# One tile of four weighed in three float32r products of split operands, and four token slots in combine

## The diff under test

Of each group of four tiles, tile 2 is no longer weighed in float32. ScalarE rounds its `hv` (128x128) and its exponentials (128x1024) to float32r; GpSimd takes what remains of `hv`, VectorE what remains of the exponentials; TensorE then adds three float32r products (high by high, high by low, low by high) to the sum, for both halves of 512 columns. This takes the place of a weighing at step 1 of the next group, three steps behind the scores of tile 2; tiles 0 and 1 are weighed two steps behind their scores, tile 3 one step. The semaphore `weighed` still counts four per group, the last of them for the split tile. In combine the token slots become four.

```diff
--- before.py
+++ after.py
@@ -302,6 +302,7 @@
     LEAD = GROUPS + 1
     UPPER = P // 2
     SET = GROUPS // 2
+    SPLIT = 2
     TILES = BLOCKS * GROUPS
     PIECE = 2 * P
     assert GROUPS * P == M and BLOCKS % 2 == 0 and CHUNKS == GROUP and KR <= UPPER and SET * P == BANK
@@ -318,6 +319,9 @@
         hv_tiles = [sb(f"hv_tiles{i}", [P, GROUP * P]) for i in range(2)]
         g_half = [sb(f"g_half{i}", [P, P, SET], F32R) for i in range(2)]
         probs = [sb(f"probs{i}", [P, M]) for i in range(GROUP)]
+        hv_high = [sb(f"hv_high{i}", [P, P], F32R) for i in range(2)]
+        hv_low = [sb(f"hv_low{i}", [P, P], F32R) for i in range(2)]
+        p_high, p_low = sb("p_high", [P, M], F32R), sb("p_low", [P, M], F32R)
         pair_sum = sb("pair_sum", [P, M])
         sums = [sb(f"sums{i}", [P, M]) for i in range(2)]
         x_res = [sb(f"x_res{i}", [P, M]) for i in range(2)]
@@ -339,6 +343,8 @@
         y_stored = [p.sem(f"y_stored{i}") for i in range(2)]
         scored, exped, weighed = p.sem("scored"), p.sem("exped"), p.sem("weighed")
         paired, summed = p.sem("paired"), p.sem("summed")
+        hv_rounded, hv_split = p.sem("hv_rounded"), p.sem("hv_split")
+        p_rounded, p_split = p.sem("p_rounded"), p.sem("p_split")
         side_full, side_free = p.sem("side_full"), p.sem("side_free")
         shift_step = p.sem("shift_step")
         total_full, total_copied = p.sem("total_full"), p.sem("total_copied")
@@ -368,6 +374,9 @@
         def has_passed(k, block):
 
             return not isinstance(k, int) or k >= block
+
+        def split_columns(slot):
+            return hv_tiles[slot][:, SPLIT * P:(SPLIT + 1) * P]
 
         def has_side(k, gi):
 
@@ -492,6 +501,16 @@
                 if h == 1:
                     done.then_inc(weighed, 1)
 
+            def weigh_split(g, slot, i, final=False):
+                pe.wait_ge(hv_split, g + 1)
+                pe.wait_ge(p_split, g + 1)
+                products = ((hv_high, p_high), (hv_high, p_low), (hv_low, p_high))
+                for at, (left, right) in enumerate(products):
+                    for h in range(2):
+                        done = nc.tensor.matmul(att[i][:, BANKS[h]], left[slot][:], right[:, BANKS[h]],
+                                                start=False, stop=final and at == len(products) - 1)
+                done.then_inc(weighed, 1)
+
             def spread_sums(k, i):
 
                 pe.wait_ge(summed, (k + 1) * (3 * GROUPS))
@@ -515,14 +534,20 @@
                         score(slot, s, i)
 
                         def before(h):
-                            if s > 0:
-                                if gi == 0 and s == 1 and h == 0 and has_passed(k, 2):
+                            if s >= 2:
+                                if gi == 0 and s == 2 and h == 0 and has_passed(k, 2):
                                     pe.wait_ge(y_ready, k - 1)
-                                weigh(s - 1, slot, i, h, first=gi == 0 and s == 1)
-                            elif gi > 0:
-                                weigh(GROUP - 1, 1 - slot, i, h)
-                            elif has_passed(k, 1):
-                                weigh(GROUP - 1, 1, 1 - i, h, final=True)
+                                weigh(s - 2, slot, i, h, first=gi == 0 and s == 2)
+                            elif s == 0:
+                                if gi > 0:
+                                    weigh(GROUP - 1, 1 - slot, i, h)
+                                elif has_passed(k, 1):
+                                    weigh(GROUP - 1, 1, 1 - i, h)
+                            elif h == 0:
+                                if gi > 0:
+                                    weigh_split(g - 1, 1 - slot, i)
+                                elif has_passed(k, 1):
+                                    weigh_split(g - 1, 1, 1 - i, final=True)
 
                         def ahead():
                             if has_side(k, gi):
@@ -551,7 +576,8 @@
             each_block(pe, run)
             pe.wait_ge(exped, BLOCKS * STEPS)
             for h in range(2):
-                weigh(GROUP - 1, 1, 1, h, final=True)
+                weigh(GROUP - 1, 1, 1, h)
+            weigh_split(BLOCKS * GROUPS - 1, 1, 1, final=True)
             pe.wait_ge(total_copied, 2 * (BLOCKS - 1))
             spread_sums(BLOCKS - 1, 1)
 
@@ -568,13 +594,24 @@
                     for s in range(GROUP):
                         t = g * GROUP + s
                         if has_passed(k, 1) or gi > 0:
-                            act.wait_ge(weighed, t - GROUP + 1)
+                            if s != SPLIT:
+                                act.wait_ge(weighed, t - (GROUP - 1 if s < SPLIT else GROUP))
                             if s < 2:
                                 act.wait_ge(summed, 3 * g - 2 + s)
                             else:
                                 act.wait_ge(paired, g)
                         act.wait_ge(scored, t + 1)
                         nc.scalar.activation(probs[s][:], scores[:], ACT.Exp).then_inc(exped, 1)
+                        if s == 0:
+                            act.wait_ge(tiles_loaded[gi % 2], 3 * DMA * (k * FILLS + gi // 2 + 1))
+                            if has_passed(k, 1) or gi >= 2:
+                                act.wait_ge(weighed, (g - 1) * GROUP)
+                            nc.scalar.copy(hv_high[gi % 2][:], split_columns(gi % 2)).then_inc(hv_rounded, 1)
+                        if s == SPLIT:
+                            act.wait_ge(exped, t + 1)
+                            if has_passed(k, 1) or gi > 0:
+                                act.wait_ge(weighed, g * GROUP)
+                            nc.scalar.copy(p_high[:], probs[s][:]).then_inc(p_rounded, 1)
                         if gi == 0 and s == 3 and has_passed(k, 1):
                             if has_passed(k, 2):
                                 act.wait_ge(y_ready, k - 1)
@@ -588,6 +625,9 @@
             def run(k, i, pair):
                 for gi in range(GROUPS):
                     g = k * GROUPS + gi
+                    pool.wait_ge(hv_rounded, g + 1)
+                    nc.gpsimd.tensor_tensor(hv_low[gi % 2][:], split_columns(gi % 2), plain(hv_high[gi % 2][:]),
+                                            ALU.subtract).then_inc(hv_split, 1)
                     if gi == 0:
                         pool.wait_ge(exped, g * GROUP + 2)
                         if has_passed(k, 2):
@@ -628,6 +668,11 @@
                     dve.wait_ge(summed, 3 * g)
                 nc.vector.tensor_tensor(pair_sum[:], probs[2][:], probs[3][:], ALU.add).then_inc(paired, 1)
 
+            def split_probs(g):
+
+                dve.wait_ge(p_rounded, g + 1)
+                nc.vector.tensor_tensor(p_low[:], probs[SPLIT][:], plain(p_high[:]), ALU.subtract).then_inc(p_split, 1)
+
             def invert(k, j):
                 cols = slice(j * P, (j + 1) * P)
                 if j % SET == 0:
@@ -680,6 +725,8 @@
                             add_pair(g - 1)
                         if has_side(k, gi):
                             reach_max(side, g + LEAD, (gi + 1) % GROUPS, s)
+                        if s == GROUP - 1:
+                            split_probs(g)
                         if gi % SET == SET // 2 and s == GROUP - 1:
                             if has_side(k, gi):
                                 shift_parts(k + 1, gi // SET, g + LEAD)
@@ -1660,7 +1707,7 @@
     GROUPS = N // G
     PAIRS = B // 2
     UNITS = B * GROUPS
-    SLOTS = 8
+    SLOTS = 4
     RESULTS = 4
     out_v = p.out.rearrange("b h w c -> (b h w) c")
     with ExitStack() as ctx:
```

## The program it belongs to

```python
# x: (4, 64, 64, 128) float32; 16 numbers per token in f and g, 128 in hv
xf = x.reshape(4, 4096, 128)
f, g = xf @ Wq, xf @ Wk
hv = xf @ Wv
scores = einsum('bnd,bmd->bnm', f, g)
beta = softmax(scores, axis=1)
att = einsum('bnc,bnm->bcm', hv, beta)
x = gamma * att.reshape(x.shape) + x
# then a prefix attention of 8 heads, and 64 experts that each take 8 tokens;
# combine adds the experts' weighted outputs to every token
```

## Baseline

| what | value |
| --- | --- |
| PE (TensorE) busy | 2373.7 us, 92% |
| DVE (VectorE) busy | 1771.7 us, 68% |
| ACT (ScalarE) busy | 1238.4 us, 48% |
| POOL (GpSimd) busy | 1544.7 us, 60% |
| a stretch of the pair stage, 700 to 1000 us | PE 300.00, DVE 209.02, ACT 119.31, POOL 192.36 us; granted clock 1.00 |
| weighing, L490 (float32), busy | 1019.6 us in 2048 records |
| side products, L467, mean of one record | 425 ns |
| maxima of side, L611, mean | 1223 ns |
| pair sums on VectorE, L629, mean | 1212 ns |
| exponentials, L577, mean | 1024 ns |
| rounding 128x1024 on ScalarE in the prefix stage, L936, mean | 1045 ns |
| additions of 128x1024 on GpSimd, L600, mean | 2357 ns |
| chain that ended last, largest entry | DMA out<-result, 1% of the span |

### One profiled run, no edit

The page is one execution under the profiler, slowest core; times in us unless marked ns, Lnnn a source line. Parts: engine busy times, 40 slices in busy tenths (PEclk is TensorE's granted clock), DMA queues, the critical chain, the costliest instruction groups (busy, mean ns, idle before and its releaser), DMA issues. The chain is left out here.

```text
span 2589.3 us, 32444 instructions
## 1 busy us (share of the span) xinstructions
PE 2373.7 (92%) x9556; PEld 1287.8 (50%) x9556; DVE 1771.7 (68%) x2206; ACT 1238.4 (48%) x1615; POOL 1544.7 (60%) x906
## 2 busy tenths in 40 slices
PE   7589999999999999999999958999999999976674
PEld 5334444444444444444444325767767676753454
DVE  7675766676667666766676335888888888879213
ACT  3213333434443333334434427877777777746320
POOL 0016666666666666666666735888888888874000
PEclk9869999999999999999999979999999999988895
DMA  6712222122212221222222211111111111103479
GB/s 193 200 45 67 67 81 72 60 75 81 78 53 76 82 79 53 81 78 81 59 68 63 68 55 28 36 28 36 36 38 35 30 36 36 28 23 131 146 252 265
DMA packets 174388, 200.71 MB, mean 78 GB/s; under 512 B 23432, under 2 KB 108240, under 8 KB 172560
## 3 DMA queue, kind: packets, MB, share of 16 engines
q1 hardware_dynamic: 150080, 178.76, 24.0%
q10 hardware_dynamic: 24208, 20.72, 2.5%
HBM read 159.18 MB, written 40.11 MB: 77 GB/s over the span
## 5 line engine op out<-in xcount | busy, mean ns | idle before, releaser
L490 PE MATMUL att<-probs,hv_tiles 128*128 128x512 f32 x2048 | 1019.6, 619 | 0.0
L577 ACT ACTIVATE probs<-scores 128x1024 f32<-128x1024 f32 x512 | 524.5, 1024 | 863.9 <-PE scores L485 863.9
L611 DVE TENSOR_REDUCE part_max<-side 128x1 f32<-128x1024 f32 x494 | 604.0, 1223 | 418.7 <-PE side L467 418.7
L603 POOL TENSOR_TENSOR sums<-sums,pair_sum 128x1024 f32<-128x1024 f32 x128 | 301.6, 2357 | 442.4 <-DVE pair_sum L629 442.4
L600 POOL TENSOR_TENSOR sums<-sums,probs 128x1024 f32<-128x1024 f32 x224 | 528.0, 2357 | 21.9 <-ACT probs L577 0.5
L490 PEld LDWEIGHTS att<-probs,hv_tiles 128*128 128x128 f32 x2048 | 347.6, 189 | 373.3 <-issue 372.5
L992 POOL TENSOR_TENSOR ve_low<-v_sb,ve_high 128x1024 fp32r<-128x1024 f32 x128 | 307.6, 2404 | 76.3 <-ACT ve_high L936 76.3
L1071 DVE TENSOR_REDUCE t_all<-parts 128x128 f32<-128x1152 f32 x128 | 288.6, 2255 | 3.3
L485 PEld LDWEIGHTS scores<-g_cols,f_tiles 50*128 50x128 f32 x1024 | 95.6, 183 | 390.9 <-issue 367.0
L485 PE MATMUL scores<-g_cols,f_tiles 50*128 50x512 f32 x1024 | 258.4, 501 | 2.1 <-DVE part_max L611 1.4
L987 POOL TENSOR_TENSOR v_sb<-v_sb,e_tok 128x1024 f32<-128x1024 f32 x128 | 241.7, 1899 | 17.0 <-ACT v_sb L931 10.2
(11 more groups left out here) (162 smaller groups left out, 2982.3 us busy)
## 6 DMA issues: line engine op xcount, KB each, us to landing
hv_tiles<-hv_scratch SPq DMA_DIRECT2D x128, 256.0 KB
w_sb<-in_L_ffn_weight SPq DMA_DIRECT2D x32, 1024.0 KB, 8.0
f_tiles<-f_scratch SPq DMA_DIRECT2D x256, 100.0 KB
f_all<-f_scratch SPq DMA_DIRECT2D x32, 384.0 KB, 6.4
xin<-in_x SPq DMA_DIRECT2D x32, 256.0 KB, 3.3
hv_scratch<-hv ACTq DMA_DIRECT2D x32, 256.0 KB, 3.4
x_res<-in_x SPq DMA_DIRECT2D x16, 512.0 KB, 4.6
y_scratch<-y_out SPq DMA_DIRECT2D x16, 512.0 KB, 5.1
```

The source lines that it names most:

```text
L490: done = nc.tensor.matmul(att[i][:, BANKS[h]], hv_tiles[slot][:, s * P:(s + 1) * P], probs[s][:, BANKS[h]], start=first, stop=final)
L577: nc.scalar.activation(probs[s][:], scores[:], ACT.Exp).then_inc(exped, 1)
L603: nc.gpsimd.tensor_tensor(sums[i][:], sums[i][:], pair_sum[:], ALU.add).then_inc(summed, 1)
L611: nc.vector.tensor_reduce(part_max[at // SET][:, at % SET, c:c + 1], source[:], AX.X, ALU.max).then_inc(side_free, 1)
```

## Timing with the edit

Slower: a run takes 1.7% more time than it did.

The changed kernel takes 2636.05 us (median; 2632.75 to 2640.61) against 2592.68 us before, a ratio of 1.0171 with a 95% interval of 1.0153 to 1.0189. It is slower by 43 us. The profiled execution's span is 2638.9 us against 2589.3 us. Of these 49.6 us, 43.0 lie ahead of the last `y_out` of the pair stage (1577.28 us against 1534.24 us). Combine, from its first operation to the end of its last addition, went from 48.8 to 50.5 us.

What follows compares the result with a forecast made beforehand. TensorE was taken to bound the pair stage. From 2592.7 us, 64 saved by cheaper weighing, 35 added for waits at step 1 and 3 for buffers and combine gave about 2566 us, range 2530 to 2598 us.

Steps and rivals of the forecast that it cites:

- the wait at step 1: Pair stage: VectorE's subtraction delays `side`, holding TensorE 0.7 us where slack is short, 0.3 us mean, some 35 us in all.
- the saving: Pair stage, tile 2: six float32r products take about 1.4 us against 1.91 us, 0.5 us less per group, some 64 us.
- the later release of the buffers: Pair stage, block boundaries: tiles' buffers come free one step later, which may cost a few us.
- for a third of the time or more: Pair stage, 700 to 1000 us: engines other than TensorE are idle at least this share, while TensorE is busy throughout.
- those with none lose almost nothing: Step 1 wait: groups without a normalisation piece at step 3 lose almost nothing, part of the 0.3 us mean.
- The way of being wrong that it named: Pair stage: VectorE's chain from step 3 to step 1 holds TensorE 0.7 us every group, 90 us against 64; slower had 0.17.
- Combine with four slots: Combine stage: its thinner prefetch may cost up to 3 us, an estimate.

## Afterwards

### Why the prediction was wrong

It forecast 2566 us, faster; measured were 2636.05 us, slower. The pair stage works in groups of four steps, 0 to 3; in each, TensorE writes the products of `side`, and may write the next `side` only when VectorE has taken the maximum of the last. The main cause of the outcome is VectorE's new subtraction of 1.22 us between the maximum of step 3 and that of step 0, which makes TensorE wait for `side` at step 1: with that subtraction left out, and all else kept, the kernel took 2565.78 us, 70 us less than the change and 27 us less than before. (That this is the time that was forecast is chance: the forecast was for the kernel with the subtraction.) The prediction had this mechanism and its place. What failed are three terms of its sum, all in the same direction, and together they turned the sign: the wait at step 1 by 32 us, the saving by 22 us, and the later release of the buffers, with combine, by 15 us.

- **"I estimate 0.3 us as the mean", the wait at step 1,** 35 us in the sum (0.3 us over 128 groups would be 38). This is the step that failed by most. Steps 1 took 22.48 us per block of eight groups with the subtraction and 17.98 us without it: 4.50 us, 0.56 us for each group, 67 us over 15 blocks. It was worked out from the slack of one group. (VectorE, too, was said to be idle "for a third of the time or more"; 209.02 us busy of 300 leave 30%.) Two things were missing. A `side` that had been held costs some 0.2 us on top of its wait: the weighing starts 0.55 us after it in place of 0.33 us, since its weights are now loaded only when the wait is over; seven of the eight steps 1 of a block took longer than 2.25 us. And "those with none lose almost nothing", said of groups in which VectorE has no piece of the normalisation at step 3, did not hold. Behind group 0, step 1 took 3.08 us: in step 3 of group 0 the totals go ahead of `side`, so VectorE's chain starts late there. Behind the last group of a block it took 2.25 us, like a step that waits for nothing, but only because TensorE had just waited 0.8 us for the shifts: with the shifts sent first it took 2.44 us.
- **"The six of a split tile should take about 1.4 us. That is 0.5 us less per group",** 64 us in the sum. The two prices were not measured in the same way. 1.91 us was the distance from the start of a float32 weighing to the next scores; 1.4 us is six times the spacing of float32r products in the middle of a run (0.24 us) and leaves out what the first and the last pair of products take beyond it, some 0.1 us each (0.57 and 0.56 us against 0.46 us for the middle pair). From its first product to the next scores the split weighing takes 1.59 us, and a step 1 that waits for nothing 2.25 us against 2.58. The saving is 0.33 us per group, 42 us over 128 groups.
- **"The tiles' buffers also come free one step later, which may cost a few us at block boundaries."** It was named, but the sum has only 3 us for this and combine together. With the new order of weighing alone, no split, and the four slots, the kernel took 2614.75 us, 22 us more than before, and the last output of the pair stage came 20.5 us later. SyncE sends the shifts for the next block behind the tiles, and these now wait for the weighing of step 1 in place of step 0. With the shifts sent first, the 0.8 us at the end of a block vanish, and some 0.27 us come back: in step 1 behind it, where VectorE's chain now ends too late, and as waits for tiles. In the change itself the waits for transfers came to 1.10 us per block, 16 us over 15 blocks.
- **The way of being wrong that it named, VectorE's chain holding TensorE in every group,** near 2620 us, had the right side. It was priced at 0.7 us per group, more than the 0.56 us measured, but against a saving of 64 us where 42 us came.
- **Combine with four slots** was put at up to 3 us; the stage took 1.7 us more in the profiled executions. No kernel changed the slots alone.

The sum with the measured terms: 2592.7 - 42 + 67 + 16 + 2 gives 2636 us. Its terms for the waits are read from the change itself, so that it closes says only that nothing large is left out.

That it is the place of the subtraction and not its load was tried by moving it ahead of the maximum of step 3, into time in which VectorE waits. With GpSimd's additions in their full width the kernel took 2708.64 us, since the subtraction then ran beside them and took 2.49 us on average; with these additions cut to 32 columns it took 2583.47 us, 9 us under the kernel before. With the additions cut and the subtraction left where the change has it, it took 2636.7 us, no different from the change itself. So in the change the loss comes from the length of VectorE's chain, and none of it was traced to GpSimd.

### What to carry to other kernels

An engine that is idle for 30% of its time can still have no room in one place: before adding 1.2 us to it, lay out the chain between the two moments at which the busy engine needs something of it (here from the maximum of one `side` to the end of the maximum of the next), and count its slack for each group, the irregular ones too. A buffer that is released one step later moves every transfer that is queued behind that release, even those that have nothing to do with it. Two waits in a row can hide each other, so a wait that is taken away may come back in part at the next place. Where one product is replaced by another, take both prices as the same distance, from the first product to whatever follows.

### What was not expected of the hardware

VectorE's subtraction of two SBUF operands took 1.23 us clear of GpSimd and 2.4 to 2.8 us beside GpSimd's additions, ending about 1.08 us after them; its reductions, which ran beside the same additions, stayed at 1.22 us on average. A `side` product that had waited for VectorE was followed by the weighing after 0.55 us in place of 0.33 us.
